# Edge stage of a graph network: words loaded singly, one-hot buffers moved, one-hots and heads made during the products of h

## The edit

- The 16 words with the bank numbers are loaded one at a time: the first ahead of each half, each further one four chunks before the chunk that uses it. Before, eight were loaded in one instruction ahead of chunks 0 and 64 of each half.
- The 16 slots of `ohs` lie in the ring of expert weights, beside the weights of h, and no longer over `xnT`, which the products of h still read. The first two experts' weights are loaded after the second half of the edge stage, no longer after the products of h.
- The counts of edges before each block are made by one comparison and one sum for all blocks, in `mT`; the transposes that spread the edges over the partitions run ahead of the products of h instead of after the second of them.
- DVE makes the destination one-hots 0 and 1, the first half's seven heads and its share of the first eight chunks between the evacuations of h; ACT makes its share of those eight chunks after two tiles of h.

```diff
-        ohs = xnT_words.bitcast(BF16).rearrange("p (b n) -> p b n", b=OHB)
+        ohs = ring[:].rearrange("p u n -> p (u n)")[:, KD * D:KD * D + OHB * 256].bitcast(BF16).rearrange("p (b n) -> p b n", b=OHB)
+        before_b = mT[:, 1, 0:(NT - 1) * P].rearrange("p (b n) -> p b n", n=P)
         ohx = zone[:, 19456:19968].bitcast(BF16).rearrange("p (b n) -> p b n", b=NT)
         pair_f = zone[:, 16384:16640].rearrange("p (t c) -> p t c", t=2)
         blk_i = zone[:, 16640:16768].bitcast(I32)
...
-            sp.wait_ge(h_done, NT)
+            sp.wait_ge(m_done, 2)
             for u in range(2):
                 sp.dma_start(weights(u, 0), we0[u]).then_inc(w_ready[u], 16)
 
...
 
             evac_transposes(0)
 
-            sc.wait_ge(ld_bc, 64)
-            for i in range(NT + 1):
+            def split_h(i):
                 if i < NT:
                     sc.wait_ge(h_evac, i + 1)
                     copy(cur0_hi[:, i, :], xn[:, i, :]).then_inc(h_hi, 1)
...
                     sc.wait_ge(h_lo, i)
                     nc.scalar.activation(xn[:, i - 1, :], xn[:, i - 1, :], ACT.Copy, scale=dwb[:, 0:1]).then_inc(h_term, 1)
 
-            sc.wait_ge(src_ready, 1)
             squares = [0]
 
             def square(h, c):
...
                     sc.wait_ge(oh_act, squares[0] - 3)
                 nc.scalar.activation(sq, iota[:, h * 512:(h + 1) * 512], ACT.Square, bias=edge_n[:, c:c + 1]).then_inc(sq_ready, 1)
                 squares[0] += 1
-                return sq.bitcast(F32), squares[0]
+                return h, c, sq.bitcast(F32), squares[0]
 
             def onehot(h, c, sq, n):
                 slot = NT + c
...
                     sc.wait_ge(oh_used, OHS + HEAD)
                 nc.scalar.activation(ohs[:, slot % OHB, :], sq, ACT.Relu, bias=1.0, scale=-2.0).then_inc(oh_act, 1)
 
+            sc.wait_ge(ld_bc, 64)
+            sc.wait_ge(src_ready, 1)
+            turns = [[c for c in range(EC) if c % OHB in ACT_TURNS[h]] for h in range(2)]
+            early = [c for c in turns[0] if NT + c <= OHB]
+            for i in range(2):
+                split_h(i)
+            first = [square(0, c) for c in early]
+            for sq in first:
+                onehot(*sq)
+            for i in range(2, NT + 1):
+                split_h(i)
+
             for h in range(2):
-                turns = [c for c in range(EC) if c % OHB in ACT_TURNS[h]]
-                ahead = square(h, turns[0])
-                for c, later in zip(turns, turns[1:] + [None]):
+                left = [c for c in turns[h] if h or c not in early]
+                ahead = square(h, left[0])
+                for later in left[1:] + [None]:
                     now = ahead
                     if later is not None:
                         ahead = square(h, later)
-                    onehot(h, c, *now)
+                    onehot(*now)
                 sc.wait_ge(m_done, h + 1)
                 for b in range(0, NT, 2):
                     copy(mT[:, b, h * 512:(h + 1) * 512], ps[:, b, :]).then_inc(m_evac_a, 1)
...
             ve.wait_ge(edges_final, 1)
             edges_to_float()
 
-            v.tensor_scalar(diag, ident[:], blk[:, 0:1], None, ALU.mult)
-            for b in range(1, NT):
-                link(v.tensor_scalar(pick, blk, float(b), None, ALU.is_lt))
-                link(v.tensor_reduce(small[:, 8 + b:9 + b], pick, X, ALU.add))
-            v.memset(zerob, 0.0).then_inc(pairf_ready, 1)
+            v.memset(zerob, 0.0)
+            v.tensor_scalar(diag, ident[:], blk[:, 0:1], None, ALU.mult).then_inc(pairf_ready, 1)
+            link(v.tensor_tensor(before_b, blk.unsqueeze(1).broadcast_to([P, NT - 1, P]),
+                                 iota[:, 1:NT].unsqueeze(2).broadcast_to([P, NT - 1, P]), ALU.is_lt))
+            v.tensor_reduce(small[:, 9:16], before_b.bitcast(F32), X, ALU.add).then_inc(pairf_ready, 1)
             ve.wait_ge(cols_done, 1)
             v.tensor_copy(edge_f, ps[:, 5, 0:2 * P].rearrange("p (t c) -> p t c", t=2))
             v.tensor_copy(lob, ps[:, 6, 0:P])
...
                 v.tensor_tensor(ohd[:, c, :], iota[:, 0:P].unsqueeze(1).broadcast_to([P, DST_BATCH, P]),
                                 dloc[:, c].unsqueeze(2).broadcast_to([P, DST_BATCH, P]), ALU.is_equal).then_inc(ohd_ready, 1)
 
-            for i in range(4):
+            def onehot_src(u, h, s_):
+                v.tensor_scalar(ohs[:, u, :], iota[:, h * 512:(h + 1) * 512], s_, None, ALU.is_equal).then_inc(oh_ready, 1)
+
+            def heads(h):
+                for b in range(1, NT):
+                    if h:
+
+                        ve.wait_ge(oh_used, OHS + HEAD)
+                    else:
+                        v.tensor_scalar(ohx[:, b, :], iota[:, 0:P], edge_x[:, 1, b:b + 1], None, ALU.is_equal)
+                    onehot_src(b, h, edge_x[:, 0, b:b + 1])
+
+            def chunks(h, g, units):
+                for u in units:
+                    if u % 4 == 0 and units is not free_units:
+
+                        ve.wait_ge(oh_used, g * OHB + (u + 4 + NT - OHB + HEAD + h * (OHS + HEAD)))
+                    if u not in ACT_TURNS[h]:
+                        onehot_src((NT + u) % OHB, h, edge_f[:, 0, bass.ds(g * OHB + u, 1)])
+
+            free_units = range(OHB - NT)
+            dst_onehots(0)
+            for i in range(2):
                 evacuate_h(i)
-            dst_onehots(0)
-            evacuate_h(4)
+            dst_onehots(1)
 
             ve.wait_ge(x_done, 1)
             link(v.tensor_copy(edge_x[:, 0:3, 1:NT], ps[:, 5, 256:280].rearrange("p (t b) -> p t b", b=NT)[:, :, 1:NT]))
...
             v.tensor_tensor(x_own, x_own, iota[:, 1:NT], ALU.is_equal)
             link(v.scalar_tensor_tensor(x_dst, iota[:, 1:NT], -float(P), x_dst, ALU.mult, ALU.add))
             link(v.scalar_tensor_tensor(x_dst, x_own, float(8 * N), x_dst, ALU.mult, ALU.add))
-            evacuate_h(5)
-            dst_onehots(1)
-            for i in range(6, NT):
+            for i in range(2, 4):
                 evacuate_h(i)
+            heads(0)
+            for i in range(4, NT - 1):
+                evacuate_h(i)
+            chunks(0, 0, free_units)
+            evacuate_h(NT - 1)
             ve.wait_ge(h_evac, NT)
             ve.sem_inc(banks_free, 1)
             split_h(NT - 1)
-
-
-
-            def onehot_src(u, h, s_):
-                v.tensor_scalar(ohs[:, u, :], iota[:, h * 512:(h + 1) * 512], s_, None, ALU.is_equal).then_inc(oh_ready, 1)
+            chunks(0, 0, range(OHB - NT, OHB))
+            for lo, hi in ((1, 2), (2, 4), (4, EC // OHB)):
+                with ve.Fori(lo, hi) as g:
+                    chunks(0, g, range(OHB))
+                if lo < 4:
+                    dst_onehots(1 + lo)
 
             for h in range(2):
-                for b in range(1, NT):
-                    if h:
-
-                        ve.wait_ge(oh_used, OHS + HEAD)
-                    else:
-                        v.tensor_scalar(ohx[:, b, :], iota[:, 0:P], edge_x[:, 1, b:b + 1], None, ALU.is_equal)
-                    onehot_src(b, h, edge_x[:, 0, b:b + 1])
-                for lo, hi in (((0, 2), (2, 4), (4, EC // OHB)) if h == 0 else ((0, EC // OHB),)):
-                    with ve.Fori(lo, hi) as g:
-                        for u in range(OHB):
-                            if u % 4 == 0:
-
-                                ve.wait_ge(oh_used, g * OHB + (u + 4 + NT - OHB + HEAD + h * (OHS + HEAD)))
-                            if u not in ACT_TURNS[h]:
-                                onehot_src((NT + u) % OHB, h, edge_f[:, 0, bass.ds(g * OHB + u, 1)])
-                    if h == 0 and lo < 4:
-                        dst_onehots(2 + lo // 2)
+                if h:
+                    heads(1)
+                    with ve.Fori(0, EC // OHB) as g:
+                        chunks(1, g, range(OHB))
                 ve.wait_ge(m_done, h + 1)
                 for b in range(1, NT, 2):
                     v.tensor_copy(mT[:, b, h * 512:(h + 1) * 512], ps[:, b, :]).then_inc(m_evac_v, 1)
...
             mm(ps[:, 7, 0:1], onesf, small[:, 3:4], True, True).then_inc(vsum_done, 1)
             for i in range(NT):
                 transpose_rows(0, i)
+
+            pe.wait_ge(pairf_ready, 1)
+            for t in range(2):
+                t_.transpose(ps[:, 5, t * P:(t + 1) * P], pair_f[:, t, :], ident[:])
+            mm(ps[:, 6, 0:P], onesf, diag, True, True)
+            pe.wait_ge(pairf_ready, 2)
+            mm(ps[:, 6, P:P + NT - 1], onesf, small[:, 9:16], True, True).then_inc(cols_done, 1)
             pe.wait_ge(ld_w0, 16)
             pe.wait_ge(viol_ready, 1)
             for i in range(NT):
...
                 for k in range(KD):
                     last = mm(ps[:, H_BANKS[i % 4], :], tokens(k, i), w0s[:, k, :], k == 0, k == KD - 1)
                 last.then_inc(h_done, 1)
-                if i == 1:
-
-                    pe.wait_ge(pairf_ready, 1)
-                    for t in range(2):
```

(20 more changed lines are left out.)

## The computation

```python
# x: 1024 x 512; src, dst: 16384 int32; edge_index = stack([src, dst])
def _L0_gnn_ref(x, edge_index, W, b, diffusion_weights):
    h = x @ W + b
    row, col = (edge_index[0], edge_index[1])
    adj = jnp.zeros((N, N), dtype=h.dtype)
    adj = adj.at[row, col].set(1.0)
    adj = adj.at[col, row].set(1.0)
    adj = adj + jnp.eye(N, dtype=h.dtype)
    row_sum = adj.sum(axis=1, keepdims=True)
    adj = adj / jnp.maximum(row_sum, 1.0)
    out = diffusion_weights[0] * h
    cur = h
    for i in range(STEPS):          # STEPS = 3
        cur = adj @ cur
        out = out + diffusion_weights[i + 1] * cur
    return jax.nn.relu(out)

x = x + _L0_gnn_ref(_layernorm(x), edge_index, ...)
x = x + _L0_ffn_ref(_layernorm(x)[None], ...)[0]   # 64 experts, top 6
x = x + _L1_gnn_ref(_layernorm(x), ...)
x = x + _L1_ffn_ref(_layernorm(x)[None], ...)[0]   # 8 experts, top 1
```

## The kernel as it stood

| what | before |
|---|---|
| median of three runs | 1071.31 us |
| profiled execution | 1076.35 us, span 1074.4 us |
| PE busy | 937.0 us (87%) |
| DVE busy | 426.9 us (40%) |
| ACT busy | 203.5 us (19%) |
| chain that ended last | PE 76%, DVE 9%, DMA 7%, issue 6% |
| of it, the edge matmuls (L1230) | 5% |
| of it, the source one-hots on DVE (L873) | 2% |

### Profiler output for the unedited kernel

One profiled execution on the slowest core, in us unless ns is written; L12 is line 12 of the kernel. 1 busy time (PEld: TensorE's weight loads), 2 busy tenths in 40 slices (PEclk: granted clock), 3 DMA queues, 4 the chain that ended last, 5 costly groups with the idle time before them and its releaser, 6 DMA issues.

```text
span 1074.4 us, 16414 instructions
## 1 busy us (share of the span) xinstructions
PE 937.0 (87%) x4692; PEld 615.7 (57%) x4693; DVE 426.9 (40%) x951; ACT 203.5 (19%) x393; POOL 205.7 (19%) x267
## 2 busy tenths in 40 slices
PE   4977789999999989899999899899963889999991
PEld 2422258778644465576776677577641336847870
DVE  5877652556593212221122211221214884422112
ACT  2377652001200001111111111111110111110110
POOL 1000000000037601111112211211217870020003
PEclk9988886999899989899999999999995999999996
DMA  8999940011414447897779998998875550056975
GB/s 324 396 385 386 386 167 1 1 36 43 157 73 190 176 128 264 317 379 272 256 248 337 380 343 273 367 351 300 310 268 155 166 152 1 1 196 243 366 272 176
DMA packets 74322, 248.20 MB, mean 231 GB/s; under 512 B 13071, under 2 KB 13711, under 8 KB 64416
## 3 DMA queue, kind: packets, MB, share of 16 engines
q1 hardware_dynamic: 53584, 200.08, 51.2%
q0 software_dynamic: 18816, 44.05, 12.2%
q10 hardware_dynamic: 1872, 3.41, 0.8%
HBM read 164.94 MB, written 83.36 MB: 231 GB/s over the span
## 4 chain that ended last, share of the span: by engine, by line
PE 76%; DVE 9%; DMA 7%; issue 6%; POOL 1%; ACT 1%; DVEq 0%; POOLq 0%; SPq 0%; ACTq 0%
PE ps L1184 62%; PE ps L1230 5%; PE ps L1362 4%; DMA ring<-in_we 2%; DVE xres L1099 2%; PE ps L1266 2%; DMA zone<-sorted_in 2%; DVE xnT L873 2%; PE ps L1364 1%; PE ps L1195 1%; DMA zone<-slot_out,gki 1%; DMA xres<-in_x 1%; DVE zone L1015 1%; POOL zone L553 1%; DVE stats L767 1%
## 5 line engine op out<-in xcount | busy, mean ns | idle before, releaser
L1184 PE MATMUL ps<-zone 128*128 128x128 f32 (+4 forms) x1200 | 221.3, 373 | 26.8 <-DVE zone L793 14.7
L1184 PEld LDWEIGHTS ps<-zone 128*128 128x128 f32 (+1 forms) x1200 | 147.8, 178 | 85.9 <-issue 73.4
L517 POOL DMA_DIRECT2D slot_out<-xnT x128 | 73.7, 576 | 356.4 <-ACT xnT L576 349.2
L1026 DVE TENSOR_TENSOR zone<-zone,ps 128x256 f32<-128x256 f32 (+1 forms) x49 | 23.0, 470 | 220.4 <-ACT zone L664 220.4
L1184 PE MATMUL ps<-ring,zone 128*64 128x256 f32 (+1 forms) x568 | 105.5, 437 | 4.9 <-DVE zone L1015 3.2
L510 POOL DMA_INDIRECT slot_in<-xn,dki x48 | 47.7, 995 | 320.2 <-issue 320.2
L1184 PE MATMUL ps<-zone,ring 128*128 128x128 f32 (+1 forms) x704 | 101.1, 304 | 2.6 <-DMA ring<-in_we 1.4
L1184 PEld LDWEIGHTS ps<-zone,ring 128*128 128x128 f32 x704 | 97.7, 197 | 6.5 <-issue 6.1
L1015 DVE COPY zone<-ps 128x512 f32<-128x512 f32 (+1 forms) x77 | 58.0, 753 | 87.7 <-PE ps L1362 48.8
L576 ACT ACTIVATE xnT<-ps 128x512 f32<-128x512 f32 (+1 forms) x109 | 59.2, 543 | 176.9 <-PE ps L1184 118.5
L1230 PE MATMUL ps<-xnT,zone 128*128 128x512 bf16 x270 | 73.9, 430 | 20.1 <-issue 11.8
(11 more groups left out here) (228 smaller groups left out, 955.0 us busy)
## 6 DMA issues: line engine op xcount, KB each, us to landing
ring<-in_we SPq DMA_DIRECT2D x39, 1536.0 KB, 8.9
zone<-in_we SPq DMA_DIRECT2D x32, 1536.0 KB, 9.6
slot_in<-zone SPq DMA_DIRECT2D x1, 24576.0 KB, 67.9
slot_out<-zone SPq DMA_DIRECT2D x1, 16384.0 KB, 110.5
zone<-slot_in SPq DMA_DIRECT2D x36, 256.0 KB, 7.5
spare<-in_we SPq DMA_DIRECT2D x6, 1536.0 KB, 7.8
slot_out<-xnT POOLq DMA_DIRECT2D x54, 128.0 KB, 7.3
zone<-slot_in SPq DMA_DIRECT2D x46, 128.0 KB, 7.5
```

The source lines that it names most:

```text
L517: pool.dma_start(rows_, src).then_inc(o_stored[u], 16)
L1026: v.tensor_tensor(act[:, u, :, 0:n], sil[:, u, :].rearrange("p (f n) -> p f n", f=KF)[:, :, 0:n], ps[:, 2 * u + 1, 0:KF * CAP].rearrange(" ...
L1184: return t_.matmul(o, l, r, start=start, stop=stop)
```

## Expected

The prediction took the chain to the products with the adjacency matrix, where TensorE often stands still between 20 and 150 us, as the bound. 10 + 2 + 3 - 0.5 = 14.5 us off gave 1057 us, range 1049 to 1066.

## On the chip

Change in run time: +1.4%.

The changed kernel takes 1087.01 us (median; 1086.01 to 1090.25), the one before 1072.36 us beside it. The ratio is 1.0135, with a 95% interval of 1.0088 to 1.0183: 1.35% slower. The profiled execution took 1087.8 us (span 1086.1 us), 11.7 us of span more than before (profiled at 1076.35 us).

A forecast was written before the change was run, and what follows sets the result against it.

The forecast's parts named there:

- the price of a load: Edge stage: a one-word load put at 0.31 us, taken from elsewhere; 16 small loads per half, 5.0 us if none is hidden.
- the half of it that was to be hidden: Edge stage: about half the small loads hidden behind waits for one-hots; some 5 of 15.4 us come back, 10 us gained.
- the four long stops: TensorE's waits ahead of chunks 0 and 64 of both halves: 4.24, 3.66, 3.49 and 4.02 us, 15.4 us in all.
- the register work: In each long stop, work following the 1.83 us load of eight words; no size of its own given.
- Waits for one-hots: Edge stage: TensorE's waits for one-hots were to hide about half of the small loads, 5.0 us per half if unhidden.
- The wait for one-hots that was forecast near chunk 32: First half, near chunk 32: two destination batches of 4.42 us and ACT's share of one-hots keep a wait; its length not given.
- The first chunk: First half: heads run near 52 us, first chunk near 54.5 instead of 60.73 us; 6.2 us, 4.24 already counted, 2 us more.
- The full clock: Edge stage: TensorE returns faster to its full clock when stops are short; 3 us gained.
- Expert weights that come later: After the edge stage: later expert weights are still in time; no cost counted.
- The transposes that spread the edges: Ahead of the products of h: the moved transposes cost about 0.5 us.
- The way to a loss: Edge stage: register work per word, over 1 us in line each; 32 cost more than four stops, 1076 us; slower 0.03.
- the other terms: Edge stage, besides the loads: 2 us for the earlier first chunk, 3 us for the clock, less 0.5 us for transposes.

## Afterwards

### Why the prediction was wrong

- **Main cause.** The change loads the words with the bank numbers (one word for eight chunks of edges) into TensorE's registers one at a time, 32 loads instead of four, and 30 of them (all but the first of each half) stop TensorE in line: most by 1.3 to 1.45 us while DMA fills big tables with zeros from SBUF (the zero-fills), by 0.7 us after them. The 30 loads took 23.7 us in all, the four of before 7.3 us. TensorE stood still 35.0 us ahead of edge matmuls instead of 20.1 us, and the edge stage, the matmuls that build the matrix of edge counts, grew from 97.5 to 108.1 us. The single loads put alone into the kernel before gave 1092.2 us, 1.0191 times its time (1.0101 to 1.0280); the change with loads of eight words gave 1074.4 us, 1.0009 times (0.9967 to 1.0051).
- **The step that failed: the price of a load, and the half of it that was to be hidden.** The prediction took 0.31 us for a load of one word, from another stage, 5.0 us for the 16 of each half, and let half of it be hidden, so that some 5 us in all would stay of the 15.4 us that the four long stops took. Measured, the stops at the loads add up to 34.8 us, 20.4 in the first half and 14.5 in the second. Three things were missed:
  - The load itself takes 0.94 to 1.03 us in this stage until 125 us and 0.60 to 0.79 us from there to 137 us, while the zero-fills run, and 0.30 us once they have ended; with the fills moved behind the edge stage it took 0.30 us in the whole stage. The 1.83 us of a load of eight words stood in that same stretch; that a small load would be cheap there was not shown.
  - The price left out the register work, which the prediction had named for the long stops. Each word costs a register operation of 0.15 us and a check of 0.02 us, before the change as after it; after a single load the wait and address arithmetic of the next chunk follows as well, and between the end of the load at 96.2 us and the next matmul at 97.0 us passed nearly 0.8 us. With the load at 0.30 us the stop was still 0.70 us, so thirty stops would have cost 21 us, more than the 15.4 us of the four, even at the price that was forecast.
  - Next to nothing hides it. TensorE's sequencer took up its instructions in order: a load that began at 95.2 us held it for 1.007 us, the last matmul already issued ended at 95.6 us, and the next one started at 97.0 us. Loading a word four chunks before its use does not help, because the chunks between are issued behind the load. A load was hidden where the sequencer had issued matmuls ahead: the first one, 1.11 us at 43.6 us, ran beside the products of h, and TensorE did not stop.
- **Waits for one-hots were thought to cover the loads.** In this stage VectorE and ScalarE for the most part ran ahead and themselves waited for TensorE (30.0 and 29.4 us). The releaser that the profile names for TensorE's stops, VectorE, is the one whose event came last, not the one TensorE needed: the same names stood over the same stops when nothing but the loads had been changed. The wait for one-hots that was forecast near chunk 32 was there with the words loaded eight at a time (3.0 us), but with single loads TensorE came later than the one-hots.
- **What was right.** The first chunk was forecast near 54.5 us, and the changed kernel ran its seven heads and four chunks from 52.4 to 54.9 us. The full clock was forecast to give back 3 us: edge matmuls were busy 69.7 us instead of 73.9, 4.2 us less, with a granted clock of 0.98 instead of 0.86 of full speed between 52 and 150 us. That came of the short stops: the change with loads of eight words had 72.1 us and 0.86. Expert weights that come later cost nothing that the trace shows.
- **What was right by luck.** The transposes that spread the edges, moved ahead of the products of h, were put at 0.5 us, and the stage began 0.52 us later. But with the transposes moved and loads of eight words it began at 51.51 us, 0.13 us earlier than before, and with the single loads alone, the transposes where they were, at 52.19 us. So the delay was not theirs; its cause is open.
- **The way to a loss** was seen: a single word that costs over 1 us in line. But it was priced at 1076 us and given a small chance. The prediction's own terms give more: 32 loads of 1 us are 16.6 us above the 15.4 us of the four stops, less the 4.5 us of the other terms, about 1083 us. The stop was about 1.35 us and the kernel took 1087 us.
- **Where the gain of the rest went, as far as one execution shows.** With loads of eight words, heads and chunks made early bring chunk 0 forward by 3.2 us, but the stop of 4.0 us still stands between heads and chunk 0, and the stops ahead of chunk 64 were longer, for a reason that stays open; the stage was 2 us shorter, too little for the whole kernel to show.

The Trainium skill's page "Runtime: NRT & Kernel Launch", in the section "Instruction fetch mechanics", says that a register load costs about 200 ns for each register even in bulk, and that loads are round trips. A round trip would fit a load that gets longer beside traffic, but no run here shows it as one. The price for each register does not agree with these loads from SBUF: without fills eight words took 0.60 us and one took 0.30 us, (0.602 - 0.302) / 7 = 0.043 us for each further word.

### What to carry to other kernels

A load into a register held TensorE's sequencer here, so price it in line, with its register work and at the traffic of the stretch where it stands, unless work for the engine has been issued ahead of it; a duration from another stage need not carry over. Splitting one stop into many pays only if the fixed part is small: here one load of eight words took 1.83 us and a load of one 0.97 us, so eight of them cost four times as much. When a wait is put down to an engine that is itself waiting for the waiter, look at the sequencer's own instructions before believing the name.

### What the runs showed of the hardware

- Zero-fills that moved about 385 GB/s out of SBUF made a load of one word from SBUF three times as long, 0.97 us instead of 0.30, and a load of eight words 1.83 us instead of 0.60. The rate alone does not set it: from 127 to 137 us, when the 16 MB fill (issued at 13.0 us, landed 110.6 us later) was done and only fills of 256 KB each ran, DMA still moved about 381 GB/s, and a load took 0.60 to 0.79 us. In the expert stage of the kernel before, with a DMA share of 0.77 to 0.91 in stretches of 100 us, 16 loads of this kind had a median of 0.31 us, the longest 0.80. Which property of the fills does it was not tried.
- The Trainium skill's page "DMA: Bandwidth & Descriptors", section "Latency and other measured facts", gives a floor of about 600 ns for such a load. Here one word took a median of 0.30 us with no fills beside it, half of that.
- With stops of about 1.35 us every 3.4 us TensorE stayed at its full level of 2.4 GHz from 52 to 104 us (granted clock 1.00). With the stops of 3 to 4 us of the kernel before it was 0.84 there, so part of that stretch ran at 1.2 GHz. The loads make the difference: from 52 to 150 us the changed kernel had 0.98, and 0.86 with its words loaded eight at a time.
